# Graph attention over eight graphs: paired projections on halves of the array, and another order of the head

### What is the reference?

```python
feats = jnp.einsum('bnf,hfo->bhno', h, kernel)
f_self = jnp.einsum('bnf,hfd->hbnd', h, attention_kernel)
f_other = jnp.einsum('bnf,hfd->hbdn', h, attention_kernel_2)
scores = jnp.einsum('hbnd,hbdm->hbnm', f_self, f_other)
masked = a_h * scores
masked = jnp.where(masked >= 0, masked, 0.2 * masked) / sqrt(16)
masked = masked + jnp.where(a_h == 0, -1e9, 0)
attn = softmax(masked, axis=-1) * (a_h != 0)
out = relu(einsum('bhnm,bhmo->bhno', attn, feats) + bias)
y = layernorm(x + out)
```

### What does the change do?

The projections of the next graph are made for two steps at a time. The nodes of both steps lie side by side in x_prep, so one set of four transposes puts one step on partitions 0 to 63 and the other on 64 to 127. The weights are loaded twice, on either half, and the key and query projections and the values of the two steps are matmuls on the upper and the lower 64 rows of the array, with two banks of the ring taken at once. The row scores are distributed over the tiles anew in such chunks.

In the head the first graph's keys are moved from the parts' place in SBUF to the keys' place by 96 DMAs in three groups (steps 0, 1 to 2, 3 to 5), not through DRAM; queries still go through DRAM. The row scores of chunk 0 go by block of 500 keys first, the adjacency of chunk 0 is loaded by halves of the columns first, and GpSimd's first fill of ones is halved, the rest being VectorE's.

```diff
+STEP_ROWS = (2,) + (4, 4, 4, 5, 4, 4, 2) + (5, 4, 4, 5, 4) * 2 + (5, 4, 4, 5, 5) + (0,)
...
-        x_prep = sb("x_prep", [ROWS, 2, BLOCKS, F])
-        xT = sb("xT", [F, SPAN])
-        parts = sb("parts", [128, 3, SPAN], bf16)
-        rest = sb("rest", [128, SPAN])
+        x_prep = sb("x_prep", [ROWS, 2, BLOCKS, 2, F])
+        xT = sb("xT", [2 * F, SPAN])
+        parts = sb("parts", [128, 2, 3, SPAN], bf16)
+        rest = sb("rest", [128, 2, SPAN])
...
-        VISITS = {"X": (2, 10), "Q": (5, 13), "V": (7, 17)}
-        ROW_START = [sum(NEXT_ROWS[:t]) for t in range(TILES + 1)]
+        VISITS = {"X": 2, "Q": 6, "V": 10}
 
         def steps_in(chunk):
             b, c = divmod(chunk, CHUNKS)
             return [(b + 1, 2 * c), (b + 1, 2 * c + 1)] if b + 1 < B and 2 * c < STEPS else []
 
         def rows_in(chunk, t):
-            return range(ROW_START[t], ROW_START[t + 1]) if chunk + 1 < ALL_CHUNKS else range(0)
+            if chunk + 1 == ALL_CHUNKS:
+                return range(0)
+            counts = STEP_ROWS if steps_in(chunk) else NEXT_ROWS
+            return range(sum(counts[:t]), sum(counts[:t + 1]))
...
-                return i // CHUNKS % BLOCKS, i // (BLOCKS * CHUNKS), i % CHUNKS
+                return i // HEADS % BLOCKS, i % HEADS, i // GROUPS
...
+            r, half = (k % BLOCKS, k // BLOCKS) if chunk == 0 else divmod(k, 2)
...
+        FIRST_KEYS = ((0, 1), (1, 3), (3, 6))
+
+        def first_keys(engine, group, heads):
+            lo, hi = FIRST_KEYS[group]
+            engine.wait_ge(prep_third, hi)
+            for h in heads:
+                for g in range(8):
+                    engine.dma_start(
+                        k_sb[g * ATT:(g + 1) * ATT, 0, h, lo * SPAN:hi * SPAN].rearrange("d (s n) -> d s n", n=SPAN),
+                        parts_first[64 + h * ATT:64 + (h + 1) * ATT, lo:hi, K_PART[g], :]
+                    ).then_inc(k_first[group][h // 2], 16)
+
+        def first_keys_moved(engine):
+            for group in range(3):
+                for e in range(2):
+                    engine.wait_ge(k_first[group][e], 2 * 128)
...
+            store_parts(0, 0)
+            first_keys(sp, 0, (2,))
+            sp.wait_ge(parts_stored[0], 48)
+            load_q(0)
+            first_keys(sp, 0, (3,))
+            first_keys(sp, 1, (2, 3))
+            store_parts(0, 1)
+            store_parts(0, 2)
+            first_keys(sp, 2, (2, 3))
+            for s in range(3, STEPS):
                 store_parts(0, s)
             parts_all_stored(0)
-            load_q(0)
-            load_k(sp, 0, 0)
-            load_k(sp, 0, 2)
             load_q(1)
...
+            load_weights(F, low_loaded)
...
+            penalty(0)
+            penalty(1)
             for s in range(STEPS):
                 split(0, s)
-                if s < 4:
-                    penalty(s)
+                if s in (1, 3):
+                    penalty(2 + s // 2)
             for i in range(4, 2 * BLOCKS):
                 penalty(i)
...
+            first_keys(act, 0, (0, 1))
             for i in range(2, 4):
                 load_adj(act, i)
-            act.wait_ge(parts_stored, STEPS * 48)
-            load_k(act, 0, 1)
-            load_k(act, 0, 3)
-            for i in range(4, 2 * BLOCKS + 2):
+            first_keys(act, 1, (0, 1))
+            for i in range(4, 6):
+                load_adj(act, i)
+            first_keys(act, 2, (0, 1))
+            for i in range(6, 2 * BLOCKS + 2):
...
+                        last = pe.transpose(row_ps[n % RING][:, cols],
+                                            x_prep[:, pair % 2, t, :, :].rearrange("p j f -> p (j f)"),
+                                            ident[0:ROWS, 0:ROWS])
...
+            def both_parts(b, pair):
+                n = SLOT["Q", b, 2 * pair]
+                ring_free(n + 1)
+                pe.wait_ge(row_emptied, SLOT["X", b, pair] + 1)
+                for j in range(2):
+                    pe.matmul(row_ps[(n + j) % RING][:, 0:SPAN], w_qk[j * F:(j + 1) * F, :], xT[j * F:(j + 1) * F, :],
+                              start=True, stop=True, tile_position=(j * F, 0)).then_inc(row_filled, 1)
+
+            def both_values(b, pair):
+                n = SLOT["V", b, 2 * pair]
+                ring_free(n + 1)
+                for t in range(BLOCKS):
+                    for j in range(2):
+                        last = pe.matmul(row_ps[(n + j) % RING][0:ROWS, t * 64:(t + 1) * 64],
+                                         xT[j * F:(j + 1) * F, t * ROWS:(t + 1) * ROWS], w_v[j * F:(j + 1) * F, :],
+                                         start=True, stop=True, tile_position=(j * F, 0))
+                        if t == BLOCKS - 1:
+                            last.then_inc(row_filled, 1)
...
+            pe.wait_ge(low_loaded, 3 * 16)
             for chunk in range(ALL_CHUNKS):
                 for t in range(TILES):
                     rows = rows_in(chunk, t)
 
                     before = (chunk, t - 1) if t > 0 else (chunk - 1, TILES - 1)
                     tile_score(chunk, t, 0)
-                    for i in rows[0:2] if t > 0 else []:
+                    shared = len(steps_in(chunk)) > 0 and t == VISITS["Q"] + 1
+                    for i in rows[0:2] if t > 0 and not shared else []:
                         row_score(chunk + 1, i)
...
+                    if steps_in(chunk):
+                        pair = chunk // CHUNKS + 1, chunk % CHUNKS
+                        if t == VISITS["X"]:
+                            visit_nodes(*pair)
+                        if t == VISITS["Q"]:
+                            both_parts(*pair)
+                        if t == VISITS["V"]:
+                            both_values(*pair)
```

More of the change, by code:

```diff
@@ L50, in gat_kernel @@
         ident = sb("ident", [128, 128])
-        w_qk = sb("w_qk", [F, 2 * HEADS * ATT])
-        w_v = sb("w_v", [F, HEADS * OUT])
+        w_qk = sb("w_qk", [2 * F, 2 * HEADS * ATT])
+        w_v = sb("w_v", [2 * F, HEADS * OUT])
         bias_rows = sb("bias_rows", [ROWS, BLOCKS, HEADS * OUT])
@@ L100, in gat_kernel @@
         const_loaded = sem("const_loaded")
+        low_loaded = sem("low_loaded")
         bias_loaded = sem("bias_loaded")
@@ L110, in gat_kernel @@
         prep_third = sem("prep_third")
-        parts_stored = sem("parts_stored")
+        parts_stored = [sem(f"parts_stored{a}") for a in range(2)]
         passed = sem("passed")
@@ L115, in gat_kernel @@
         q_loaded = [sem(f"q_loaded{a}") for a in range(3)]
+        k_first = [[sem(f"k_first{g}_{e}") for e in range(2)] for g in range(3)]
+        ones_made = sem("ones_made")
         adj_loaded = [sem(f"adj_loaded{a}") for a in range(2)]
@@ L178, in ring_order @@
                         yield "max", chunk + 1, 0
-                    for n, (b, s) in enumerate(steps_in(chunk)):
-                        for kind in "XQV":
-                            if t == VISITS[kind][n]:
+                    if steps_in(chunk) and t == VISITS["X"]:
+                        yield "X", chunk // CHUNKS + 1, chunk % CHUNKS
+                    for b, s in steps_in(chunk):
+                        for kind in "QV":
+                            if t == VISITS[kind]:
                                 yield kind, b, s
@@ L187, in parts_of @@
         def parts_of(b, s):
-            return parts_first[:, s, :, :] if b == 0 else parts
+            return parts_first[:, s, :, :] if b == 0 else parts[:, s % 2, :, :]
         def alone(engine, semaphore, value):
@@ L192, in alone, with penalty_of, penalties_before @@
             engine.sem_inc(passed, 1)
+        def penalty_of(i):
+            chunk, k = divmod(i, 2 * BLOCKS)
+            r, half = (k % BLOCKS, k // BLOCKS) if chunk == 0 else divmod(k, 2)
+            return chunk, r, half
+        def penalties_before(chunk, r, half):
+            return chunk * 2 * BLOCKS + (half * BLOCKS + r if chunk == 0 else 2 * r + half)
         def load_adj(engine, i):
-            row, half = divmod(i, 2)
+            chunk, r, half = penalty_of(i)
+            row = chunk * BLOCKS + r
             if i >= 2:
@@ L199, in load_adj @@
             for lo, hi in ((0, 112), (112, ROWS)):
-                engine.dma_start(adj_in[lo:hi, half, :],
+                engine.dma_start(adj_in[lo:hi, i % 2, :],
                                  adj_rows[row * ROWS + lo:row * ROWS + hi, half * (N // 2):(half + 1) * (N // 2)]
-                                 ).then_inc(adj_loaded[half], 16)
+                                 ).then_inc(adj_loaded[i % 2], 16)
+        FIRST_KEYS = ((0, 1), (1, 3), (3, 6))
[12 more added lines that the diff above has]
+                    engine.wait_ge(k_first[group][e], 2 * 128)
         def load_k(engine, b, h):
+            if b == 1:
+                first_keys_moved(engine)
             if b >= 2:
@@ L214, in load_step @@
             def load_step(b, s):
[L215 to L220, removed]
```

(126 more changed lines are left out.)

### What did one profiled run look like?

One profiled execution on the slowest core, in us unless ns is written; L12 is line 12 of the kernel. 1 busy time (PEld: TensorE's weight loads), 2 busy tenths in 40 slices (PEclk: granted clock), 3 DMA queues, 4 the chain that ended last, 5 costly groups with the idle time before them and its releaser, 6 DMA issues.

```text
span 4892.4 us, 115577 instructions
## 1 busy us (share of the span) xinstructions
PE 4761.1 (97%) x46992; PEld 2314.9 (47%) x46992; DVE 3217.7 (66%) x10272; ACT 4409.7 (90%) x4689; POOL 944.2 (19%) x929
## 2 busy tenths in 40 slices
PE   6999999999999999999999999999999999999998
PEld 2444444444444444444444444444444444444443
DVE  5666666666666666666666666666666666666661
ACT  0789999899989999999998999998999999999998
POOL 4122112211222112211211112111211122112110
PEclk9999999999999999999999999999999999999999
DMA  5232423242332423233322242232522234223210
GB/s 125 71 99 67 93 59 100 72 90 70 88 78 71 98 69 88 71 81 82 98 64 76 70 107 73 68 80 71 116 73 65 66 99 95 64 59 96 71 41 3
DMA packets 192989, 382.25 MB, mean 78 GB/s; under 512 B 97352, under 2 KB 140360, under 8 KB 192456
## 3 DMA queue, kind: packets, MB, share of 16 engines
q1 hardware_dynamic: 190404, 365.82, 30.5%
q10 hardware_dynamic: 2052, 9.04, 0.8%
HBM read 349.62 MB, written 24.58 MB: 76 GB/s over the span
## 4 chain that ended last, share of the span: by engine, by line
PE 88%; DVE 5%; DMA 3%; issue 1%; ACT 1%; SPq 1%; POOL 0%; ACTq 0%; DVEq 0%; POOLq 0%
PE sums_ps L701 24%; PE tile L681 22%; PE tile L670 20%; PE row L651 19%; DVE unread L508 2%; DMA diag<-shift_parts_sb 2%; SPq L261 1%; PE row L628 1%; PE row L636 1%; ACT tile L441 1%; DMA adj_in<-in_adj 1%; PE row L713 1%; PE row L619 1%; ACT probs L449 0%; DVE shift_rest L535 0%
## 5 line engine op out<-in xcount | busy, mean ns | idle before, releaser
L508 DVE CUSTOM_DVE_ANT_0 unread<-row,pen 125x500 bf16<-125x500 f32 x4608 | 2926.2, 675 | 1369.9 <-PE row L651 1346.9
L441 ACT ACTIVATE tile<-tile 125x1000 f32<-125x1000 f32 x2304 | 2178.1, 987 | 333.1 <-PE tile L670 273.0
L449 ACT ACTIVATE probs<-tile 125x1000 f32<-125x1000 f32 x2304 | 2219.4, 1003 | 133.3 <-PE tile L681 29.4
L681 PEld LDWEIGHTS tile<-diag,pen 128*128 128x128 bf16 x18432 | 1127.8, 98 | 758.4 <-ACT tile L441 449.0
L681 PE MATMUL tile<-diag,pen 128*128 128x125 bf16 x18432 | 1425.8, 219 | 26.4 <-DMA diag<-shift_parts_sb 23.5
L701 PE MATMUL sums_ps<-probs,v_sb 125*32 125x250 f32 x18432 | 1450.1, 386 | 0.7 <-ACT probs L449 0.7
L651 PE MATMUL row<-k_sb,q_sb 128*128 128x500 bf16 x4608 | 1352.3, 378 | 32.1 <-DMA k_sb<-qk_parts 16.8
L670 PE MATMUL tile<-q_sb,k_sb 128*128 128x500 bf16 x4608 | 1360.0, 377 | 18.2 <-ACT probs L449 17.5
L355 POOL TENSOR_SCALAR pen<-adj_in 125x1500 bf16<-125x1500 f32 x384 | 553.9, 1442 | 2896.7 <-PE tile L681 2150.6
L670 PEld LDWEIGHTS tile<-q_sb,k_sb 128*128 128x128 bf16 x4608 | 358.3, 98 | 717.3 <-ACT probs L449 362.3
L701 PEld LDWEIGHTS sums_ps<-probs,v_sb 125*32 125x32 f32 x18432 | 363.1, 108 | 597.6 <-issue 459.4
(11 more groups left out here) (54 smaller groups left out, 690.3 us busy)
## 6 DMA issues: line engine op xcount, KB each, us to landing
adj_in<-in_adj SPq DMA_DIRECT2D x374, 656.2 KB
adj_in<-in_adj SPq DMA_DIRECT2D x374, 76.2 KB
k_sb<-qk_parts SPq DMA_DIRECT2D x240, 93.8 KB, 5.0
q_sb<-qk_parts SPq DMA_DIRECT2D x96, 187.5 KB, 3.4
qk_parts<-parts SPq DMA_DIRECT2D x126, 125.0 KB
adj_in<-in_adj ACTq DMA_DIRECT2D x10, 656.2 KB
q_sb<-qk_parts SPq DMA_DIRECT2D x48, 125.0 KB, 3.9
x_in<-in_x SPq DMA_DIRECT2D x48, 125.0 KB
```

Of the source, the lines that this page charges most:

```text
L441: act.activation(tile_ps[t % 2][0:ROWS, :, 0:SPAN], tile_ps[t % 2][0:ROWS, :, 0:SPAN], ACT.Prelu, scale=1.0 / SLOPE, alpha=SLOPE).then_inc ...
L449: act.activation(probs[0:ROWS, quad % 2, 2 * half:2 * half + 2, :], tile_ps[t % 2][0:ROWS, :, 0:SPAN], ACT.Exp, scale=SLOPE / ATT ** 0.5). ...
L508: dve.tensor_tensor_reduce(out=unread[:, n % RING, :], in0=row_ps[n % RING][0:ROWS, 0:SPAN], in1=pen[0:ROWS, chunk % 2, r, g * SPAN:(g + 1 ...
L681: last = pe.matmul(tile_ps[half][:, e, r * ROWS:(r + 1) * ROWS], pen[:, chunk % 2, r, t * ROWS:t * ROWS + WIDE], diag[:, chunk % 2, r, 2 * ...
```

### How fast was the old version?

| | before |
|---|---|
| median of 3 runs | 4893.46 us (4889.33 to 4894.47) |
| the profiled execution | 4894.22 us, span 4892.4 us |
| TensorE matmul (PE) busy | 4761.1 us, 97% |
| TensorE weight load (PEld) busy | 2314.9 us, 47% |
| ScalarE (ACT) busy | 4409.7 us, 90% |
| VectorE (DVE) busy | 3217.7 us, 66% |
| GpSimd (POOL) busy | 944.2 us, 19% |
| DMA, mean | 78 GB/s |
| chain that ended last, by engine | PE 88%, DVE 5%, DMA 3% |

### What was expected?

Behind the head TensorE, busy 97% of the span, was taken to set the pace, with ScalarE close behind. 35 us behind the head and 29 us in it made 64 us, so 4829 us, range 4798 to 4860 us.

### Did it help?

Change in run time: -1.4%.

| | before | after |
|---|---|---|
| median | 4892.55 us (4889.33 to 4894.47, 4 runs) | 4822.6 us (4818.24 to 4823.2, 4 runs) |
| ratio after / before, 95% interval | | 0.9857 [0.9842, 0.9871] |
| span of the profiled execution | 4892.4 us | 4820.6 us |
| TensorE matmul busy | 4761.1 us | 4712.3 us |
| ScalarE busy | 4409.7 us, 90% | 4412.6 us, 92% |

The spans differ by 71.8 us. The first sweep's first mask comes 137.99 - 111.63 = 26.4 us earlier; the other 45.4 us are gained behind it, almost all in the chunks that make projections. By the usual lengths it would be 21 x (101.54 - 99.27) = 48 us.

A forecast was written before the change was run, and what follows sets the result against it.

The forecast's parts named there:

- 35 us were forecast behind the head: Chunks with projections: transposes save 9 us, paired key and query projections 22, values 10, less 6 back to ScalarE.
- 29 us in the head: Head: row scores end near 100 us instead of 132, 29 us won after allowing 3 us for late constants.
- The 3 us allowed for constants loaded late: Head: 3 us set against the earlier end of the row scores, leaving 29 us won.
- the 8 us that I had feared: Head: row scores wait some 8 us for later keys and adjacency, on queues issuing 96 small transfers.
- The strongest way to the other side: Halves don't overlap, head wins nothing, ring-slot and ScalarE waits cost 0.6 us a chunk: about 4910 us; slower given 0.02.

### Why the prediction came out right, and which of its steps did not

The change took 70 us off a kernel of 4892.55 us (ratio 0.9857 [0.9842, 0.9871]); 4829 us was forecast and 4822.6 us measured. The main cause is in two parts. Behind the head, about 45 us: TensorE is the engine without a gap, and two 500-node steps of the next graph's projections, put on the upper and lower 64 rows of its array, cost what one had cost (key and query projections 1.04 us for two, 1.03 us for one). In the head, the part before the first sweep, 24 to 27 us: the first chunk's row scores start 11 us earlier and no longer stop for 15 us. With the whole old head and the paired projections the kernel took 4845.48 us. That 4829 us came so near was in part luck: 35 us were forecast behind the head where 45 came, and 29 us in the head where 26 came.

1. *TensorE sets the pace and every microsecond of projections is paid.* Right. Chunks without projections last 96.49 us in both kernels; those with them went from 101.54 to 99.27 us, and where a pair's projections were made 1.70 us longer (both steps on one half of the array) these chunks grew by 1.70 us.

2. *The key and query projections of a pair run side by side, 22 us.* Right: the pair costs 1.04 us, one step had cost 1.03 us, and 21 x 1.02 = 21 us are gone. With both steps of a pair on one half of the array (the first step made twice, the second left out, all else alike), the keys and queries cost 1.87 us a pair and the values 1.89 us, chunks with projections 100.97 us, and the kernel 4854.25 us. So 36 us of the gain (21 x 1.70 us by the trace; 34 us by the timed ratios) are overlap of the halves. Another 0.19 and about 0.13 us a pair come from making two visits one, overlap or no. The page "TensorEngine Tiling (Array Packing)" of the Trainium skill, section Tiling Modes, says that different tiles of the array can load weights and multiply in parallel; this trace agrees, for two tiles of 64 rows in fp32, with 1.04 us for four matmuls and their weight loads against 1.87 us.

3. *The values overlap only by half, since each short matmul has its own weight load of 185 ns: 10 us.* This term was mis-sized, and it is the step that failed behind the head. Sixteen matmuls with sixteen weight loads take 1.02 us, as eight had taken: 21 x 1.0 = 21 us. With all of them on one half they took 1.89 us. The weight loads into the two halves overlap like the matmuls: the 336 loads of the values, 185 ns each, kept the load path busy for 20.0 us on two halves and for 38.2 us on one. That is 11 us more than forecast, and it is more than the whole 6 us by which the forecast was off.

4. *One set of transposes serves two steps, 9 us.* Right in size: 0.48 us a pair for 2 x 0.45 us, 21 x 0.42 = 9 us.

5. *ScalarE, with 3.83 us of work a tile, becomes the limit in the tile with two row scores and takes 6 us back.* The size was right, the reason was not: 0.24 us a chunk, 21 x 0.24 = 5 us, most of it in the tile behind the double projection, which takes 3.69 us where TensorE's own work is 3.92 - 0.42 = 3.50 us. In the chain that ended last that tile's mask waits for ScalarE's leaky ReLU (1.00 us), since no row scores stand between the tile's scores to fill the time. But ScalarE had itself stood idle for 1.10 us before that ReLU, and where it stood idle for 1.93 us (both steps on one half of the array) the tile took 3.69 us just the same. So it is the duration of one ReLU, not the amount of ScalarE's work. No run changed the distribution of row scores.

6. *In the head the row scores start at about 32 us, lose 8 us in stalls, and end near 100 us: 29 us.* The sum was nearly right, 26.4 us at the first mask, but the steps were not, and that they nearly cancelled was luck. The row scores start at 47.4 us, 15 us later than forecast, lose nothing where 8 us were forecast, and end at 105.8 us. The 3 us allowed for constants loaded late were not spent either: TensorE's first work starts at 11.14 us, before at 11.47 us. I had looked at when the keys could arrive and not at GpSimd's order of work. It waits 13.23 us for the third adjacency fill, which stands in front of the third step's split; VectorE's subtraction waits 10.43 us for GpSimd, TensorE's values 8.64 us for VectorE, and the row scores stand behind the values. With all splits put in front of that fill, the row scores started at 38.7 us and the kernel took 4812.84 us, by the ratios to the kernel before 7 us less than the kernel after. That kernel lost 2.7 us to waits for keys, so part of the 8 us that I had feared was only hidden behind the late start.

7. *What carries the head.* With the keys moved on chip but row scores and adjacency in the old order, TensorE made three scores from 47 us on, waited 21.07 us for the last keys, and the kernel took 4841.63 us. With the whole old head it took 4845.48 us. So the shorter way of the keys alone saves 3 to 4 us at most; added to it, the order by key block, which asks for one sixth of the keys and half of the adjacency at a time, is worth 22 us, because it lets the work run behind the transfers. No run had the new order with the keys through DRAM. The kernel before waited 14.6 us for adjacency in the head, so an estimate is that the order alone might have won up to about 15 us; this stays open.

The strongest way to the other side (halves that don't overlap, transfers that crowd out the adjacency) was tried in its first half: without overlap the kernel took 4854.25 us, still 35 us less than the kernel before beside it.

### What carries over to other kernels?

Where TensorE has no gaps and its matmuls use 64 rows, look for two independent ones to put on the halves of the array: here two took the time of one in fp32, weight loads included, so short matmuls with a weight load each gain as much as long ones. Before you estimate a head from the arrival of its data, walk down the program order of every engine that touches it: an engine that waits in order for something not yet needed holds up all that stands behind it. An earlier or shorter transfer pays only if its consumer is ordered so that its first pieces are enough to go on with.

### What did the runs show of the hardware that was not expected?

- Two fp32 projections of 500 columns in a row on one half of the array cost 1.87 us, one alone 1.03 us; two visits of eight value matmuls 1.89 us against about 2 x 1.01 us. An estimate from these differences is that some 0.1 to 0.2 us of a visit do not depend on how much is done in it; what they are was not isolated.
- A DMA of 16 partitions from SBUF to SBUF takes about 0.62 us of its queue to issue (median of 96, longest 2.5 us), where the 16 key loads from DRAM in one queue before took 7.37 us, 0.46 us each. The last of the 96 moves was issued at 70 us.
- TensorE's granted clock was 0.51 (1.2 of 2.4 GHz for nearly all of it) over 45 to 100 us in the kernel with the splits first (0.78 over 40 to 50 us, 0.98 over 110 to 120 us), where TensorE made one row score after the other at VectorE's pace; in the kernel after it was 1.00 in the same stretch. The matmuls of row scores took 599 and 598 ns there on the mean, and from the first mask to the transposes of the first sweep's sums it was 106.4 and 106.7 us, so nothing was lost by it. In both before and after, the first six microseconds of the first sweep run at half pace (two row scores in 0.83 us, then in 0.42 us), although the granted clock reads 1.00.
